# Attention and a 16-expert layer on one core: 79 scattered tiles in each expert phase, not 80

## The diff under test

The last group of each phase delivers three tiles in place of four. The waits for delivery sum the tiles that were really delivered into a buffer. Reads, products and norms of the 80th tile stay as they were.

```diff
+        def delivered_tiles(g):
+
+            return CHUNK - 1 if g % PHASE == PHASE - 1 else CHUNK
+
...
         def await_delivery(engine, g):
-            engine.wait_ge(delivered[g % OUT_BUFFERS], 16 * CHUNK * (g // OUT_BUFFERS + 1))
+            engine.wait_ge(delivered[g % OUT_BUFFERS],
+                           16 * sum(delivered_tiles(i) for i in range(g % OUT_BUFFERS, g + 1, OUT_BUFFERS)))
...
                 target, size = (out_rows_v, N) if second(g) else (partial, E * REGION)
-                for t in range(CHUNK):
+                for t in range(delivered_tiles(g)):
                     index = rows[:, t, column:column + 1].bitcast(U32)
                     pool.indirect_dma_start(
```

## What the kernel has to compute

```python
def _L0_ffn_ref(x, Wr, br, W1, b1, g1, be1, W2, b2):
    ...
    topk_w, topk_idx = jax.lax.top_k(probs, TOP_K)          # TOP_K = 2 of 16 experts
    topk_w = topk_w / jnp.clip(jnp.sum(topk_w, axis=-1, keepdims=True), 1e-09)
    h = jnp.einsum('nc,ech->neh', x_flat, W1) + b1
    h = _layernorm(h, g1, be1)
    h = jax.nn.gelu(h, approximate=False)
    expert_out = jnp.einsum('neh,eho->neo', h, W2) + b2
    sel = jnp.take_along_axis(expert_out, topk_idx[:, :, None], axis=1)
    y_flat = jnp.sum(sel * topk_w[:, :, None], axis=1)
    return y_flat.reshape(*orig_shape, y_flat.shape[-1])
x = L0_attn_x
x = _layernorm(x + _L0_attn_ref(x, ...), axis=-1)
x = _layernorm(x + _L0_ffn_ref(x, ...), axis=-1)
```

## Baseline

| | before |
|---|---|
| median of 3 runs | 596.99 us (595.01 to 597.99) |
| profiled execution: time, span | 596.16 us, 594.4 us |
| TensorE, VectorE busy | 84%, 73% |
| ScalarE, GpSimd busy | 60%, 60% |
| scatters of `deliver` | 80 to `partial_rows`, 80 to the output |
| first read of `partial_rows` | at 467.86 us |

### One profiled run, no edit

The page is one execution under the profiler, slowest core; times in us unless marked ns, Lnnn a source line. Parts: engine busy times, 40 slices in busy tenths (PEclk is TensorE's granted clock), DMA queues, the critical chain, the costliest instruction groups (busy, mean ns, idle before and its releaser), DMA issues.

```text
span 594.4 us, 12401 instructions
## 1 busy us (share of the span) xinstructions
PE 499.9 (84%) x3011; PEld 389.4 (66%) x3011; DVE 435.2 (73%) x2081; ACT 357.4 (60%) x868; POOL 354.3 (60%) x450
## 2 busy tenths in 40 slices
PE   8999999999999999999982679979898097887720
PEld 6777777777877777777761268867676076765520
DVE  4879788788887788877876168866774288888960
ACT  3757986567665676656732127757565077777730
POOL 1011157576565765767777754777777246767775
PEclk9999999999999999999996759989989688889855
DMA  5800000011000110011001564554331145455310
GB/s 185 260 9 1 1 23 25 29 38 36 19 25 32 38 34 18 29 34 38 32 29 36 156 151 121 154 143 131 102 100 35 50 126 139 140 144 147 97 43 0
DMA packets 54676, 43.83 MB, mean 74 GB/s; under 512 B 10825, under 2 KB 48409, under 8 KB 54608
## 3 DMA queue, kind: packets, MB, share of 16 engines
q1 hardware_dynamic: 44240, 25.44, 16.2%
q0 software_dynamic: 9216, 17.07, 8.8%
q10 hardware_dynamic: 1152, 0.54, 0.4%
HBM read 22.73 MB, written 22.35 MB: 76 GB/s over the span
## 4 chain that ended last, share of the span: by engine, by line
PE 52%; DVE 11%; issue 10%; SPq 8%; POOL 8%; DMA 5%; ACT 4%; POOLq 0%; ACTq 0%; DVEq 0%
PE value_sum L599 9%; PE turned L579 9%; POOL partial_rows L486 5%; PE scores L499 5%; PE scores L501 4%; PE scores L500 4%; SPq L353 4%; SPq L346 3%; DMA partial_rows<-row_out,row_in 3%; PE work L608 2%; PE value_sum L501 2%; PE value_sum L499 2%; PE value_sum L500 2%; PE scores L738 2%; DVE raw_max L1018 2%
## 5 line engine op out<-in xcount | busy, mean ns | idle before, releaser
L446 POOL DMA_INDIRECT routed_rows<-x,place x128 | 125.5, 981 | 46.8 <-issue 33.7
L486 POOL DMA_INDIRECT out_dram<-row_out,row_in x80 | 78.6, 982 | 45.1 <-issue 23.9
L486 POOL DMA_INDIRECT partial_rows<-row_out,row_in x80 | 78.6, 983 | 35.0 <-issue 21.1
L1018 DVE TENSOR_REDUCE raw_max<-scores 128x1 f32<-128x1024 f32 x64 | 78.2, 1221 | 15.4 <-PE scores L501 14.7
L920 ACT ACTIVATE actT<-turned,g_cols 128x128 f32<-128x128 f32 x160 | 60.3, 457 | 29.4 <-PE turned L752 26.7
L802 ACT ACTIVATE probs<-scores,minus_max 128x1024 f32<-128x1024 f32 x64 | 72.1, 1127 | 9.5 <-DVE minus_max L1020 9.5
L579 PE MATMUL turned<-ident,probs 128*128 128x128 f32 x512 | 67.1, 274 | 2.7 <-ACT probs L802 2.5
L579 PEld LDWEIGHTS turned<-ident,probs 128*128 128x128 f32 x512 | 58.2, 141 | 10.0 <-ACT probs L802 5.0
L813 ACT COPY pT<-turned 128x512 f32<-128x512 f32 x64 | 37.4, 585 | 45.0 <-PE turned L579 45.0
L910 ACT ACTIVATE normed<-scores,row_rstd 128x128 f32<-128x128 f32 x160 | 45.5, 371 | 29.1 <-DVE row_rstd L1285 29.0
L599 PE MATMUL value_sum<-pT,x_tok 128*128 128x512 f32 x128 | 60.2, 594 | 0.0
(11 more groups left out here) (225 smaller groups left out, 1154.7 us busy)
## 6 DMA issues: line engine op xcount, KB each, us to landing
row_in<-routed_rows SPq DMA_DIRECT2D x160, 66.0 KB
partial_in<-partial_rows SPq DMA_DIRECT2D x80, 64.0 KB
x_tok<-in_L_attn_x_dram SPq DMA_DIRECT2D x8, 512.0 KB, 4.2
routed_rows<-x,place POOLq DMA_INDIRECT x128, 2.3
routed_rows<-pad_row SPq DMA_DIRECT2D x24, 66.0 KB
partial_rows<-row_out,row_in POOLq DMA_INDIRECT x80
out_dram<-row_out,row_in POOLq DMA_INDIRECT x80
partial_rows<-pad_row SPq DMA_DIRECT2D x16, 64.0 KB
```

The source lines that it names most:

```text
L446: pool.indirect_dma_start(routed[s], bass.IndirectOffsetOnAxis(ap=place[rows_buffer(C)][:, t, s:s + 1], axis=0), x1[rows_buffer(C)][:, t, ...
L486: pool.indirect_dma_start(target, bass.IndirectOffsetOnAxis(ap=index, axis=0), row_out[g % OUT_BUFFERS][:, t, :], None, bounds_check=size ...
L1018: then(dve.tensor_reduce(raw_max[:, b:b + 1], scores[b][:], AX.XY, ALU.max, negate=True))
```

## On the chip

Change in run time: -0.79%.

The changed kernel took 591.72 us (median of 5 runs, 590.92 to 592.76) beside 596.32 us for the kernel before (5 runs, 595.01 to 597.99): a ratio of 0.9921, with a 95% interval of 0.9899 to 0.9944. Timed a second time, on another occasion and with more executions, it took 592.58 us (12 runs, 589.10 to 594.86) beside 595.54 us (23 runs, 593.18 to 597.27): 0.9953, interval 0.9933 to 0.9974. Whether by 4.6 us or by 3.0 us is the question of the experiments.

A forecast was written before the change was run, and what follows sets the result against it. GpSimd, issuing scatters one by one, was taken to bound both phase ends; one scatter fewer at each gives 2 x 1.29 = 2.58 us off 596.99 us, so 594.4 us, range 592.6 to 596.6 us.

The forecast's parts named there:

- two scatters, one beat each: Where each phase ends, GpSimd issues one scatter fewer, each costing 0.98 us plus 0.30 us issue: 2 x 1.29 = 2.58 us.
- The boundary between the phases: End of first phase: SyncE's first read of partial rows awaits the last landing, so the second phase moves forward 1.29 us.
- The end: End of the kernel: GpSimd is behind, so the tail hangs on the scatter before and the program ends 1.29 us earlier.
- The waits for delivery cost nothing: At the waits for delivery: they only count to a smaller number, so nothing is added to the time.
- The rival that was named: Second phase loses the boundary's 1.29 us and as much again, through a badly timed read or TensorE's clock: 597.5 us; no separate chance.

## Review

### Why the prediction was right in its mechanism and wrong in its size

**The main cause: two scatters, one beat each.** GpSimd issues the scatters one behind another, and in both places where the change takes one out the program waits for the last. Over versions with 76, 79, 80 and 81 scatters the first phase's scatters spanned 96.58, 100.5, 101.75 and 103.02 us, 1.29 us for each scatter, and GpSimd never waited between them. With four scatters left out in each phase the kernel took 10.9 us less (9.3 to 12.6); with one more in each phase, 3.6 us more (2.4 to 4.8); with one left out in one phase alone, 1.1 and 1.0 us less, which alone can't be told from nothing. The change proper is thus worth 2.6 us, and about 0.1 us from the last scatter to the end of the program, which was 5.54 us before and 5.45 us after.

**The boundary between the phases: right.** The prediction said that the first read of the partial rows follows the last landing, so that the second phase moves forward whole. The read came 2.77 us after the last scatter before, and 2.75 us after; from there to the first scatter of the output it took 13.61 and 13.63 us.

**The end: right.** GpSimd was forecast to be behind at the end, so that its last scatter sets the time. The end came 5.54 us after the start of that scatter before and 5.45 us after. The backlog was large enough that with four fewer scatters in each phase the last one still started 4.8 us after ScalarE's last row.

**The waits for delivery cost nothing: right**, as nothing new shows up in the profile at them.

**What failed: the sum started from 596.99 us, and its range allowed too little for differences between executions.** 594.4 us was 596.99 - 2.58, with nothing added. The range, 592.6 to 596.6 us, allowed 1.8 us on the fast side, while single executions of the changed kernel lie 5.8 us apart; and the clock was reckoned with only as something that could lose the gain again. The first timing, 591.72 us, lies below that range. It is 2.7 us below the forecast, for three reasons. First, the median of three executions was high: with 29 executions the kernel before took 595.58 us, and with 23, 595.54 us, 1.4 us less. From there the same sum gives 593.0 us. Second, the changed kernel took 592.58 us when 12 executions of it were timed (589.10 to 594.86), 0.4 us less than that, a ratio of 0.9953 where the forecast meant 0.9957. Third, its first five executions had a median 0.9 us below that of these 12; why just these five came out low is not shown. The two medians of the first timing, 591.72 beside 596.32 us with five executions each, lie 1.6 us further apart than those of the second; its interval (0.9899 to 0.9944) leaves the forecast ratio out, that of the second timing (0.9933 to 0.9974) holds it. That the second ratio comes so close to the forecast, to 0.0004, is partly luck: its interval is ten times as wide.

**Where the extra 2.7 us of the profiles lie.** The spans of the two profiles differ by 5.25 us, 2.7 us more than the beats. Of this, 0.7 us come up before TensorE's first expert work and 1.2 us between that and the first scatter of the first phase, both ahead of anything that the change touches. They go with TensorE's granted clock. It reached its upper level at 6.40 us before and at 4.72 us after, and in the handover to the expert phases it stood at half level for 13.7 us before and 10.2 us after. In eight profiles of seven programs that don't differ at the start, the rise came at 4.20 to 7.32 us, and the first softmax came in the same order, from 13.77 to 15.30 us. The handover, from TensorE's first transpose of expert rows to the first scatter, took 21.63 us with 3.4 us of half level and 25.47 us with 20.5 us, in order in between; two pairs with equal half level lie 0.1 and 0.2 us apart. That the clock is the cause there is seen inside it: from one group of eight expert products to the next took 4.85 us at half level and 3.42 us at full level, and TensorE's own work makes 1.38 us of the difference. One of the seven leaves out the matmuls that bridge the handover; its clock stayed at half level through it (17.6 us) and it took 24.64 us, at its place in that order, though its whole time, 593.04 us and 0.5 us above the changed kernel's, could not be told from it. The remaining 0.7 us are less waiting of GpSimd in the second phase. This waiting, counted as what is beyond 1.29 us between two starts, came out at 3.5 to 5.8 us over the eight profiles, at 4.9 and at 3.5 us in two executions of the changed kernel alone. What sets it stays open.

**The rival that was named** (the gain of the boundary lost again inside the second phase, 597.5 us) did not come. One of its two agents, the clock, did act, but at the start and in the handover, ahead of the change, and in this pair of profiles it fell in favour of the change by luck.

What stays open is whether the change has any effect beyond the beats. The last timing leaves between 1.5 and 4.0 us for the whole (0.9974 and 0.9933 of 595.5), where beats and tail are 2.7 us. Between the versions with 76 and with 81 scatters in each phase, ten scatters apart, the medians differ by 15.2 us, 1.5 us for each, where beats (12.9 us) and the longer tail (1.1 us) account for 14.0 us.

### What to carry to other kernels

Where an engine works off a queue of fixed-price operations and is behind when a phase or the program ends, each operation that does nothing is worth its full beat there; count those beats at every such end. In this kernel that was seen at two ends, for one to four scatters fewer and one more; what one is worth elsewhere in a phase no run shows. An effect of half a per cent is no larger than what two executions of one program differ by here, so start the sum from many executions, make the range as wide as their spread, and check it with a larger dose (four operations in place of one) before looking for a second mechanism. And cut two traces at shared events first: a difference ahead of the first changed instruction is not the change's.

### What the runs showed of the hardware that was not expected

- The moment at which TensorE's clock rises is not the program's alone. Programs with the same first 300 us saw it rise at 4.20 to 7.32 us, and half-level stretches of 3.4 to 20.5 us in the same handover. With it the first softmax moved by 1.5 us and the handover by 3.8 us over the eight profiles; in the two profiles of one and the same program, by 0.3 and by 0.7 us. The Trainium skill ("TensorE: Matmul & The Clock Gate", Part 1) puts the penalty of the first rise below 1% of a typical kernel's span; the 1.5 us here are 0.3% of it, but the handover adds more, and together they are larger than the effect of this change.
- The chain of waits can change its engine with the clock: in one handover it ran through TensorE at half level (eight products in 2.08 us), in another through VectorE at full level (the same in 1.16 us), in programs that are equal there.
- A scatter whose 128 indices are all out of bounds costs GpSimd 0.98 us and 0.30 us of issue like any other, and its transfer on the chain still took 2.1 us until it counted as landed, against 2.2 to 2.3 us for tiles of the first phase that do hold rows (chain of waits of the changed kernel from 421 to 450 us). That it is empty shows in the packets of its queue: the last nine scatters of the first phase and the last ten of the second moved 576 bytes each, a full tile 65,600. The lists of this input fill 71 and 70 tiles.
